# Routed rows turned by VectorE's block transpose instead of TensorE, in a three-layer kernel with a mixture of experts

### Which function is being tuned?

```python
def reference(x, w_qkv, ..., gate_w, w1, w2, shared_w1, shared_w2):
    x = x + attention(layernorm(x), ...)
    x = x + ffn(layernorm(x), gate_w, w1, w2, shared_w1, shared_w2)
    x = x + convolution(layernorm(x), delta, alpha, beta, gamma)
    return x + ffn(layernorm(x), gate_w, w1, w2, shared_w1, shared_w2)

def ffn(x, gate_w, w1, w2, shared_w1, shared_w2):   # w1 (16, 352, 256), w2 (16, 256, 176)
    shared_out = silu_and_mul(xf @ shared_w1.T) @ shared_w2.T
    probs = softmax(xf @ gate_w.T)
    routing_weights, selected = top_k(probs, 6)
    combine = zeros((T, 16)).at[arange(T)[:, None], selected].add(routing_weights)
    act = silu_and_mul(einsum('th,eoh->teo', xf, w1))
    moe_out = einsum('te,tei,ehi->th', combine, act, w2)
    return moe_out + shared_out
```

### What was edited?

For routed items the rows are no longer turned on TensorE and copied out by ScalarE. Two items' rows (256 rows) are loaded together, by four DMAs, one for each quarter a of the partitions: quarter a gets the 64 features 64a to 64a + 63 of all 256 rows, in runs of 256 bytes, where before each row arrived in one run of 1 KB. One VectorE transpose an item, in blocks of 32 x 32, then puts features on the partitions. The order of the features on the partitions is another than before, so the gate and up weights of the routed experts are copied within DRAM into that order once (8 DMAs of whole 1 KB rows) and loaded from the copy; these loads now come at steps n % 4 == 3. Load buffers go from five of one item to three of two. The shared expert's items are turned on TensorE as before. The cost table of the list scheduler is changed for R items too, so the order of the list can differ.

```diff
--- before.py
+++ after.py
@@ -42,6 +42,7 @@
 LAG = 8
 LAGS = 4
 BLOCKS_MAX = 87
+TB = 32
 ROUND = 1.5 * 2.0 ** 23
 SLOTS = []
 
@@ -917,7 +918,7 @@
 
             dve_t = max(dve_t, t + 0.4)
             if item is not None and item[0] != "L":
-                dve_t += 0.44 + (0.08 if item[0] == "S" and item[3] == 0 else 0)
+                dve_t += 0.44 + (0.08 if item[0] == "S" and item[3] == 0 else 0) + (0.16 if item[0] == "R" else 0)
             if split < SPLITS and (n in (FIRST + 2, FIRST + 3) or n > 0 and n % 4 == 2):
                 dve_t += 0.38
                 split += 1
@@ -956,7 +957,7 @@
                 break
             extra = 0.7 if any(w[0] == "ranks" for w in at_pe.get(n, ())) else 0.0
             t = max(t, dve_t - 2.45)
-            t += (0.25 if item and item[0] == "L" else 1.0) + extra
+            t += (0.25 if item and item[0] == "L" else 0.91 if item and item[0] == "R" else 1.0) + extra
             n += 1
 
         while pool_t <= t:
@@ -1001,6 +1002,7 @@
         U32, I32 = mybir.dt.uint32, mybir.dt.int32
         xs = SLOTS
         ys = [nc.dram_tensor(f"ys{i}", (BLOCKS_MAX * P, E), F32, kind="Internal").ap() for i in range(3)]
+        w1_turned = nc.dram_tensor("w1_turned", (P, FM, KE * 2 * P), F32, kind="Internal").ap()
         shared = nc.dram_tensor("ysh", (2, B, NT, P, E), F32, kind="Internal").ap()
 
 
@@ -1020,14 +1022,19 @@
         closes = lambda n: is_r(n) or items[n][0] == "S" and items[n][3] == 1
         late = lambda n: items[n][0] == "S" and items[n][1] in PUT_OFF
         gates = lambda n: items[n][0] == "L" or items[n][0] == "S" and items[n][3] == 0 and items[n][1] not in GATE_FIRST
-        TIX, OIX, RIX, FIX, LIX = ([sum(f(i) for i in range(n)) for n in range(NI + 1)]
-                                   for f in (own_x, closes, is_r, full, gates))
+        pe_turns = lambda n: own_x(n) and not is_r(n)
+        TIX, OIX, RIX, FIX, LIX, PIX = ([sum(f(i) for i in range(n)) for n in range(NI + 1)]
+                                        for f in (own_x, closes, is_r, full, gates, pe_turns))
         XIX = lambda n: TIX[n + 1] - 1
+        SX = lambda n: PIX[n + 1] - 1
         USERS = {}
         for n in range(NI):
             USERS[XIX(n)] = n
         R_ITEMS = [n for n in range(NI) if is_r(n)]
         LAST = {g: max(n for n in range(NI) if items[n][:2] == ("R", g)) for g in range(len(GROUPS))}
+        PAIRS = [n for n in R_ITEMS if items[n][2] % 2 == 0]
+        PAIR = {n: len([k for k in PAIRS if k <= n]) - 1 for n in R_ITEMS}
+        both = lambda n: items[n][2] + 1 < NBK[items[n][1]]
         S_LAST = {q: items.index(("S", q, B - 1, 1)) for q in range(TT)}
         by_time = lambda table: {n: [k for k in table if table[k] == n] for n in set(table.values())}
 
@@ -1043,8 +1050,8 @@
         xn5 = sb("xn5", [P, 5, B, E])
         acc = sb("acc", [P, 3, B, E])
         ysh = sb("ysh_sb", [P, 2, B, E])
-        NXI, NY = 5, 4
-        xin = sb("xin", [P, NXI, E])
+        NXI, NY = 3, 4
+        xin = sb("xin", [P, NXI, 2, E])
         xt = sb("xt", [P, 3, E])
         sg = sb("sg", [P, 2, IH])
         ac = sb("ac", [P, 2, 240])
@@ -1112,7 +1119,7 @@
         EXPERT = psum[0:1, 3, 2 * E - P:2 * E]
 
         names = """const made wh wl taps_in taps_a taps_v taps_d taps_p stat eps root xn lgc sm ex mask rank idx tb tab
-                   t x g sg m a ah al d y link sum1 lags conv silu sum3 more zero minus norm space""".split()
+                   turned t x xd g sg m a ah al d y link sum1 lags conv silu sum3 more zero minus norm space""".split()
         s = {n: sem("f_" + n) for n in names}
         s_stage = [sem(f"f_stage{i}") for i in range(4)]
         s_ws = sem("f_ws")
@@ -1157,13 +1164,22 @@
             def gate_up_rows(i):
                 e, at = EXPERTS[i], 0
                 for c, lo, hi in pieces(e * IH, e * IH + IH):
-                    of = w1[:, c].rearrange("p (k g f) -> p k g f", k=KE, g=2)[:, :, :, lo:hi]
+                    of = (w1 if e >= NX else w1_turned)[:, c].rearrange("p (k g f) -> p k g f", k=KE, g=2)[:, :, :, lo:hi]
                     width = WE + NX if e == NX else WE
                     to = (ws[:, 0:KE * width] if e == NX else w[:, min(e, NX), 0:KE * width]).rearrange("p (k n) -> p k n", k=KE)
                     for k in range(KE):
                         sp.dma_start(to[:, k, 0:WE].rearrange("p (g f) -> p g f", g=2)[:, :, at:at + hi - lo],
                                      of[:, k]).then_inc(s_ws if i < 2 else s_w1, 16)
                     at += hi - lo
+
+            def turn_weights():
+
+                for a in range(P // TB):
+                    for k in range(KE):
+                        lo = (KE * TB * a + TB * k) % P
+                        of = w1[lo:lo + TB, 0:FM].rearrange("p c (k n) -> k p c n", k=KE)[KE * TB * a // P]
+                        to = w1_turned[TB * a:TB * a + TB].rearrange("p c (k n) -> k p c n", k=KE)[k]
+                        sp.dma_start(to, of).then_inc(s["turned"], 16)
 
             def down_rows(i):
                 e, to = EXPERTS[i], stage(i)
@@ -1181,12 +1197,16 @@
 
             def block_rows(n):
                 _, g, i = items[n]
-                r = RIX[n]
+                p = PAIR[n]
+                count = 2 if both(n) else 1
                 if i == 0:
                     sp.wait_ge(s_sc[g], SCATTERED[g])
-                if r >= NXI:
-                    sp.wait_ge(s["t"], XIX(R_ITEMS[r - NXI]) + 1)
-                sp.dma_start(xin[:, r % NXI], xs[g % 3][i * P:i * P + P, :]).then_inc(s_xi[r % NXI], 16)
+                if p >= NXI:
+                    sp.wait_ge(s["xd"], RIX[PAIRS[p - NXI + 1]])
+                of = xs[g % 3][i * P:(i + count) * P, :].rearrange("(j r) (a n) -> a r j n", r=TB, n=KE * TB)
+                for a in range(P // TB):
+                    to = xin[TB * a:TB * a + TB, p % NXI, 0:count].rearrange("r i (c n) -> r (i c) n", n=KE * TB)
+                    sp.dma_start(to, of[a]).then_inc(s_xi[p % NXI], 16)
 
             def block_out(n):
                 m = OIX[n]
@@ -1248,18 +1268,23 @@
             sp.wait_ge(s["taps_d"], 1)
             sp.wait_ge(s["taps_a"], 3)
             load_rows(2)
-            early = 2
+            turn_weights()
+            early = wanted = 2
             SUMS = by_time(SUMS_AT)
             OUTS = by_time({q: POS["conv", q] + 3 if q < NT else POS[("more", q) if q in PUT_OFF else ("rows", q, B - 1)] + 3 for q in range(TT)})
             LOADS_AT = by_time({q: POS["norm", 0, q - 3] + 1 for q in range(3, NT)})
             for n in range(FIRST, END):
                 for i in ([early] if n % 4 == 1 and early < len(EXPERTS) else []):
-                    gate_up_rows(i)
                     down_rows(i)
                     early += 1
+                for i in ([wanted] if n > 0 and n % 4 == 3 and wanted < len(EXPERTS) else []):
+                    if i == 2:
+                        sp.wait_ge(s["turned"], 16 * KE * P // TB)
+                    gate_up_rows(i)
+                    wanted += 1
                 for q in LOADS_AT.get(n, ()):
                     load_rows(q)
-                if 0 <= n + 4 < NI and is_r(n + 4):
+                if 0 <= n + 4 < NI and n + 4 in PAIRS:
                     block_rows(n + 4)
                 if 0 <= n - 5 < NI and closes(n - 5) and not late(n - 5):
                     block_out(n - 5)
@@ -1317,7 +1342,7 @@
                 if b == 0 and q == GROUPS[g][0]:
                     pool.wait_ge(s["idx"], g + 1)
                     if g >= 3:
-                        pool.wait_ge(s["t"], XIX(LAST[g - 3]) + 1)
+                        pool.wait_ge(s["xd"], RIX[LAST[g - 3]] + 1)
                 for k in range(TOPK):
                     at = idx[:, g % 3, local(q, b), k:k + 1]
                     pool.indirect_dma_start(xs[g % 3][0:NBK[g] * P, :], bass.IndirectOffsetOnAxis(at, 0), xn(q)[:, b, :],
@@ -1351,7 +1376,7 @@
         def _(act):
             def high(n):
                 i = XIX(n)
-                act.wait_ge(s["t"], i + 1)
+                act.wait_ge(s["t"], SX(n) + 1)
                 if i >= 3:
                     act.wait_ge(s["g"], USERS[i - 3] + 1)
                 act.activation(xt[:, i % 3], XT, ACT.Copy).then_inc(s["x"], 1)
@@ -1406,7 +1431,7 @@
 
                         for p in [p for p in (*range(4), *range(NT, q + NT)) if p % 5 == (q + NT) % 5][-1:]:
                             act.wait_ge(s_sc[GROUP[p]], SCATTERED[GROUP[p]])
-                            act.wait_ge(s["t"], XIX(S_LAST[p]) + 1)
+                            act.wait_ge(s["t"], SX(S_LAST[p]) + 1)
                 for b in (2 * part, 2 * part + 1):
                     last = act.activation(to[:, b], of[:, b], ACT.Identity, scale=rstd[:, k % 4, b:b + 1], bias=bias[:, k % 4, b:b + 1])
                     last.then_inc(s["norm"], 1)
@@ -1433,7 +1458,7 @@
             for n in range(FIRST, END):
                 if 0 <= n < NI and full(n):
                     silu(n)
```

(35 more changed lines are left out.)

### Where does the old version spend its time?

The page is one execution under the profiler, slowest core; times in us unless marked ns, Lnnn a source line. Parts: engine busy times, 40 slices in busy tenths (PEclk is TensorE's granted clock), DMA queues, the critical chain, the costliest instruction groups (busy, mean ns, idle before and its releaser), DMA issues.

```text
span 2183.9 us, 44148 instructions
## 1 busy us (share of the span) xinstructions
PE 1991.9 (91%) x11870; PEld 1395.1 (64%) x11870; DVE 1419.2 (65%) x3810; ACT 1226.2 (56%) x3036; POOL 1454.2 (67%) x2052
## 2 busy tenths in 40 slices
PE   5888999899885999999999999999999499999995
PEld 4444544544334777777777776777777377777774
DVE  4767788787875776444675787647775164666656
ACT  2565676676754565555566565645656255555542
POOL 1434455454662888888730887888778588858757
PEclk8797898899986999999999999999999799999998
DMA  4296678655606545666654666536656356767633
GB/s 114 37 242 132 194 213 192 157 121 95 119 11 174 178 154 196 203 202 198 190 165 146 192 201 198 182 121 186 196 179 203 112 183 197 223 213 212 194 94 100
DMA packets 262467, 361.47 MB, mean 166 GB/s; under 512 B 51552, under 2 KB 226976, under 8 KB 261536
## 3 DMA queue, kind: packets, MB, share of 16 engines
q1 hardware_dynamic: 224608, 256.35, 41.8%
q0 software_dynamic: 36864, 100.71, 14.4%
q10 hardware_dynamic: 768, 1.57, 0.5%
HBM read 209.34 MB, written 180.22 MB: 178 GB/s over the span
## 4 chain that ended last, share of the span: by engine, by line
PE 53%; POOL 7%; DVE 4%; issue 3%; ACT 1%; DMA 1%; DVEq 0%; SPq 0%; ACTq 0%; POOLq 0%
PE ffn_psum L1761 28%; PE ffn_psum L1790 14%; PE ffn_psum L1770 5%; PE ffn_psum L1729 5%; POOL xs L1323 2%; POOL rows L1338 2%; POOL spaced L1313 2%; PE ffn_psum L1742 0%; DVE ysh_sb L1634 0%; DVE al L1534 0%; DMA xin<-xs 0%; DVE acc L1634 0%; DVE ac L1529 0%; PE ffn_psum L1806 0%; ACT xn L1411 0%
## 5 line engine op out<-in xcount | busy, mean ns | idle before, releaser
L1761 PE MATMUL ffn_psum<-w,xt 128*128 (+1 forms) x2152 | 740.4, 467 | 14.6 <-issue 14.1
L1338 POOL DMA_INDIRECT rows<-ys,idx x384 | 376.4, 980 | 157.7 <-DMA ys<-yo 95.6
L1761 PEld LDWEIGHTS ffn_psum<-w,xt 128*128 128x128 f32 x2152 | 369.2, 192 | 147.7 <-issue 34.5
L1790 PE MATMUL ffn_psum<-wd,ah 128*128 (+1 forms) x1806 | 447.2, 316 | 7.4 <-DVE al L1534 6.1
L1364 ACT ACTIVATE sg<-ffn_psum 128x176 f32<-128x176 f32 x602 | 191.1, 317 | 457.3 <-PE ffn_psum L1761 342.8
L1534 DVE TENSOR_TENSOR al<-ffn_psum,ah 128x256 fp32r<-128x256 f32 x602 | 254.3, 422 | 220.1 <-ACT ah L1371 131.6
L470 DVE TENSOR_TENSOR a<-a 128x1024 f32<-128x1024 f32 (+2 forms) x304 | 328.6, 1105 | 101.1 <-ACT a L366 100.5
L366 ACT ACTIVATE a<-attn_psum 128x1024 f32<-128x1024 f32 (+1 forms) x320 | 290.6, 942 | 127.4 <-PE attn_psum L690 126.8
L1313 POOL TENSOR_TENSOR spaced<-f_ident 128x128 f32<-128x128 f32 x768 | 334.1, 435 | 18.8
L1323 POOL DMA_INDIRECT xs<-xn,idx x288 | 293.0, 1017 | 80.4 <-issue 46.9
L1790 PEld LDWEIGHTS ffn_psum<-wd,ah 128*128 128x128 f32 x1806 | 302.0, 191 | 29.0 <-issue 11.7
(11 more groups left out here) (193 smaller groups left out, 2675.3 us busy)
## 6 DMA issues: line engine op xcount, KB each, us to landing
xin<-xs SPq DMA_DIRECT2D x474, 128.0 KB
ys<-yo SPq DMA_DIRECT2D x474, 128.0 KB
acc<-x SPq DMA_DIRECT2D x24, 512.0 KB
qt<-by_head SPq DMA_DIRECT2D x42, 256.0 KB, 8.7
kt<-by_head SPq DMA_DIRECT2D x42, 256.0 KB, 8.8
xs<-x SPq DMA_DIRECT2D x3, 2944.0 KB, 20.1
by_head<-sq SPq DMA_DIRECT2D x14, 512.0 KB, 5.4
by_head<-cs SPq DMA_DIRECT2D x14, 512.0 KB, 6.8
```

The source lines that it names most:

```text
L1338: pool.indirect_dma_start(rowset(q, b)[:, k, :], None, ys[g % 3][0:NBK[g] * P, :], bass.IndirectOffsetOnAxis(at, 0)).then_inc(s_rows[j % 4 ...
L1761: last = pe.matmul(GU(n)[:, 0:wide], x[:, k * P:(k + 1) * P], of(k), start=k == 0, stop=k == KE - 1)
L1790: last = pe.matmul(Y(m), a[:, part * P:part * P + P], of(i), start=opens and j == 0, stop=closes(n) and j == len(terms) - 1, skip_group_ch ...
```

### How fast was the old version?

| what | value |
|---|---|
| time, median of 3 | 2186.16 us (2178.75 to 2188.24) |
| span of the profiled execution | 2183.9 us |
| PE busy | 1991.9 us, 91% |
| VectorE (DVE) busy | 1419.2 us, 65% |
| ScalarE (ACT) busy | 1226.2 us, 56% |
| GpSimd (POOL) busy | 1454.2 us, 67% |
| chain that ended last | PE 53%, POOL 7%, DVE 4% |
| DMA packets | 262467, of them 51552 under 512 B |
| routed items | first rows turned at 842.9 us, last at 2083.7 us |

### What was predicted before the run?

The prediction took TensorE to set the pace where the change acts, with GpSimd bounding two stretches. Its sum was 2186 - 104 + 20 + 15 + 10 = 2127 us, range 2080 to 2200 us.

### Faster or slower?

Slower: a run takes 4.8% more time than it did.

| what | before | after |
|---|---|---|
| median time | 2182.45 us (4 runs, 2178.61 to 2188.24) | 2286.18 us (4 runs, 2273.42 to 2295.8) |
| profiled span | 2183.9 us | 2282.3 us |
| PE busy | 1991.9 us | 1879.3 us |
| PE not busy in the span | 192.0 us | 403.0 us |

The kernel became slower: the ratio is 1.048, with a 95% interval from 1.0437 to 1.0523. TensorE has 112.6 us less work in the trace and stands idle 211.0 us longer, which gives the 98.4 us by which the profiled span grew. The stretch up to 700 us, which is attention and the start of the next part, holds 17.4 us of that drop in busy time (593.25 against 575.81 us, with 29 fewer matmul records). Part of it is work that starts later: the first gate/up products of the feed-forward part began at 703.5 us instead of 695.6 us. Behind 700 us the busy time fell by 95.2 us and the idle time rose by 193.6 us.

The account below looks back on a forecast made before the run.

Parts of the forecast that it names:

- The saving on TensorE: Between routed items, turning rows leaves TensorE's chain: 0.22 us from each of 474 items, at most 104 us saved.
- bursts: VectorE's ranking and sums, with 0.4 us more per routed item for the transpose, will reach TensorE: 20 us charged.
- rows that arrive late: Routed-row loads leave about three items ahead, now in 512 packets of 256 B an item; some arrive late: 15 us.
- filled DMA engines: Strongest slower case: small packets fill DMA, turns wait on their pair's rows, items take 2.3 us, about 2235 us.
- the 0.75 to 0.95 of the forecast: DMA busy share, rising from 0.6 if a small packet of the routed-row loads takes 20 to 40 ns.
- a longer hole: Before 1720 us TensorE starves 28.9 us during scatters; time won just before partly lengthens that wait: 10 us.
- Reordering the weights: Copying the weights into the new order ends well before the first routed item: 0 us charged.

### Why was the prediction wrong?

**The direction and the range failed.** A gain to 2127 us was forecast, with 2080 to 2200 us as the range; the time was 2286 us. The saving on TensorE came, and was more than given back in three waits for scatters, which the changed list of work starts too shortly before their rows are needed. That is the main cause: TensorE waited 215.5 us for routed rows, where it had waited 29.1 us.

**The saving on TensorE was right.** The forecast took 0.22 us away from each of 474 routed items, 104 us in all. In full stretches an item went from 2.2 to 2.00 us, and behind 700 us TensorE was busy 95.2 us less. The step that sets the pace was read rightly from the chain: products 1.19 and 0.59 us, turn of the activations 0.22 us.

**VectorE's transpose was sized well and cost less than charged.** The forecast took 0.4 us for a transpose and 20 us for bursts. The transpose took 0.437 us, and TensorE's down products waited 11.9 us for VectorE's subtraction, against 4.8 us before: 7 us more, not 20. This is the group on the page of the kernel after (line, engine, operation, tile and shape, count; busy, mean ns; idle before, releaser):

```profile
L1564 DVE STREAM_TRANSPOSE xt<-xin 128x256 f32<-128x256 f32 x474 | 207.3, 437 | 219.7 <-DMA xin<-xs 219.5
```

The Trainium skill, page "VectorE: DVE Perf Modes", section "The three transpose paths", says that VectorE transposes 32 x 32 blocks and not a whole 128 x 128. That is why the change needs loads by quarters and reordered weights. No run here shows what a whole transpose would do.

**The small packets held up almost nothing.** The forecast charged 15 us for rows that arrive late, and named filled DMA engines as the strongest way to a slower kernel. Here are all packets and the hardware queue of the kernel after, 840 to 2180 us (packets, MB, share of 16 engines):

```profile
DMA packets 377587, 231.01 MB, mean 172 GB/s; under 512 B 275648, under 2 KB 356928, under 8 KB 377440
...
q1 hardware_dynamic: 346672, 145.19, 39.1%
```

The packets of the hardware queue rose from 157,920 to 346,672 in the stretch of the routed items, and the mean time of one fell from 47 to 24 ns (39.1% of 16 x 1340 us, over 346,672). The share of the queue went from 36.8% to 39.1%, but that mean takes in the holes, in which no routed rows are loaded. The engine time for the same 145 MB rose by 14% (36.8% of 1250 us, 39.1% of 1340 us). From 1050 to 1250 us, where neither kernel has a hole, the share of the queue went from 39.3% to 49.8% and that of all DMA from 0.57 to 0.71, just under the 0.75 to 0.95 of the forecast. Worked again, its own figures (512 packets of 20 to 40 ns an item for 128 of 47 ns) give 0.13 to 0.45 of 16 x 2.0 us more, so 0.73 to 1.05: its upper end was too low. Of VectorE's 219.5 us of waits for rows, three pieces of 82.2, 94.3 and 39.4 us are the holes; 3.6 us are left for all others. The Trainium skill, page "DMA: Bandwidth & Descriptors", section "Specifications", gives 512 bytes as the smallest transfer at full rate. The trace fits this in part: 256-byte pieces cost 14% more engine time for the same bytes, and only those 3.6 us of waits stand beside it.

**The step that failed is the wait for scatters.** The forecast saw that TensorE starved 28.9 us in one place before 1720 us while GpSimd scattered, and charged 10 us for a longer hole. It left the order of the work as it was: that the change also makes a new list was put at nothing. TensorE now waits in three places, 82.4, 93.7 and 38.4 us, and for turned rows 215.5 us in all, against 29.1 us for rows before. The difference is 186.4 us, out of 193.6 us of idle time that TensorE gained behind 700 us. These rows, before and after, are of a small instruction that stands twice among each routed item's gate/up products; they give the start of the first and of the last:

```profile
L1761 PEldq FUSED_REGOPS  x948: 46/46/46, 846.9 to 2086.6; - x190
...
L1795 PEldq FUSED_REGOPS  x948: 46/46/46, 856.2 to 2176.2; - x190
```

Between the two lie 1239.7 us before and 1320.0 us after, 80.3 us more. That is 186.4 us more waiting and 474 x 0.22 = 104 us less work, to within 2 us. The first of them starts 9.3 us later, and what follows the last takes 8.8 us longer, which gives the 98.4 us. What made the end longer was not followed up.

**Reordering the weights was not free.** The forecast put it at 0, as it ends before the first routed item. But SyncE issues its 8 DMAs ahead of loads of the activations that the first layer norm waits for. Rows of SyncE's timeline, first of the kernel before, then two of the kernel after (start, duration in us):

```profile
681.60 4.24 SPq L1155 DMA_DIRECT2D acc<-x  x2
...
669.76 13.42 SPq L1182 DMA_DIRECT2D w_turned<-w  x8
...
688.66 0.97 SPq L1162 DMA_DIRECT2D acc<-x  x2
```

The 8 issues took 13.42 us and stand in the chain of waits. The loads ahead of them left 4.0 us earlier than before, and the first gate/up products began 7.9 us later, so by these two figures the reordering cost about 12 us.

**GpSimd did not get slower; it started late.** Its busy time was 1454.2 us before and 1449.7 us after, and a scatter took 1.0 us in both. The scatters of group 3 (groups count from 0; 72 scatters, one every 1.6 us, so about 115 us) stand in these windows of 50 us from 1300 to 1500 us (us, busy and count of the scatters, granted clock of TensorE, DMA share, GB/s). The kernel before:

```profile
1300.00:1350.00 50.00, 14.79 (x13) 1.00 0.50 160
1350.00:1400.00 50.00, 28.16 (x29) 1.00 0.62 208
1400.00:1450.00 50.00, 28.61 (x29) 1.00 0.41 147
1450.00:1500.00 50.00, 2.73 (x3) 1.00 0.52 154
```

The kernel after:

```profile
1300.00:1350.00 50.00, 0.00 (x0) 1.00 0.62 174
1350.00:1400.00 50.00, 19.84 (x19) 1.00 0.33 110
1400.00:1450.00 50.00, 29.89 (x31) 0.65 0.21 85
1450.00:1500.00 50.00, 22.67 (x23) 0.53 0.34 109
```

Before, the burst was over by about 1455 us. After, it runs to about 1486 us, some 30 us later, though TensorE goes through its items a tenth faster. From about 1411 to 1493 us TensorE has nothing to do. What held GpSimd stands in its waits, before in 1250 to 2090 us:

```profile
POOL xs L1323 <- DVE idx L1582: 14.9, 2, 8.9
POOL f_rstd L1298 <- DVE f_mv L1512: 11.0, 8, 4.0
```

and after in 1250 to 2180 us:

```profile
POOL rows L1363 <- DVE acc L1662: 88.9, 14, 10.7
POOL f_rstd L1323 <- DVE f_mv L1537: 80.7, 8, 17.4
POOL xs L1348 <- DVE idx L1617: 32.0, 3, 19.8
```

GpSimd waited 201.6 us for results of VectorE (sums of gathered rows, layer-norm statistics, places of the tokens) where it had waited 25.9 us (and 41.1 us for stored results). These results form a ring: gathers feed the sums, the sums feed the statistics, the norms feed the routing, and the routing feeds the scatters.

**VectorE delivered late because the list puts those jobs late.** Each engine does its jobs in an order fixed ahead, each in a given step of the item list. A job listed for a later step comes later, however free the engine is; VectorE was busy 116.8 us of the 145 us from 1250 to 1395 us (81%). The change also alters two costs in the function that makes the list: a routed item costs VectorE 0.16 more and the whole step 0.91 instead of 1.0. The function gives these item numbers:

```
                                       gate logits start, tiles 8 to 15          first routed item, groups 3, 4, 5
before                                 207 228 280 311 341 400 431 459           361 456 547
after (both costs)                     227 263 309 350 383 424 471 512           345 452 547
changed source, both costs taken back  207 228 280 311 341 400 431 459           361 456 547
0.16 alone                             209 236 286 329 357 408 451 477           361 456 547
0.91 alone                             220 244 292 337 357 412 450 474           361 456 547
```

With both costs the second half of the ring is listed 20 to 53 items later, and the routed items that need it up to 16 items earlier, since the shared expert's tile 11 and the logits of tiles 11 and 12 now stand behind the first of group 3.

A group's scatters can start when VectorE has written the places of its tokens, the rows to which they are scattered. The lead is the number of items from the step of that job to the group's first routed item. These are the rows of VectorE's timeline that end that job, before, for group 3:

```profile
1326.20 0.21 DVE L1582 TENSOR_SCALAR idx<-slots 128x96 uint32<-128x96 f32 x1
```

and after, for groups 3, 4 and 5, each with the first turn of the group's rows behind it:

```profile
1366.45 0.21 DVE L1617 TENSOR_SCALAR idx<-slots 128x96 uint32<-128x96 f32 x1
...
1491.92 0.45 DVE L1564 STREAM_TRANSPOSE xt<-xin 128x256 f32<-128x256 f32 x1 [82.16 <-DMA xin<-xs]
...
1683.49 0.21 DVE L1617 TENSOR_SCALAR idx<-slots 128x96 uint32<-128x96 f32 x1
...
1808.69 0.45 DVE L1564 STREAM_TRANSPOSE xt<-xin 128x256 f32<-128x256 f32 x1 [94.31 <-DMA xin<-xs]
...
1965.03 0.20 DVE L1617 TENSOR_SCALAR idx<-slots 128x64 uint32<-128x64 f32 x1
...
2048.40 0.45 DVE L1564 STREAM_TRANSPOSE xt<-xin 128x256 f32<-128x256 f32 x1 [39.41 <-DMA xin<-xs]
```

| group | step of the places, before and after | lead, before and after | after: lead x 2.0 us | after: places to first rows turned | difference | wait of TensorE |
|---|---|---|---|---|---|---|
| 3 | 286, 323 | 75, 22 | 44 us | 125.3 us | 81 us | 82.4 us |
| 4 | 407, 436 | 49, 16 | 32 us | 125.0 us | 93 us | 93.7 us |
| 5 | 465, 524 | 82, 23 | 46 us | 83.2 us | 37 us | 38.4 us |

The lead in the list and the time of a burst give each of the three waits to within 2 us. With the leads of the old list at 2.0 us an item, 150, 98 and 164 us, only group 4 would still wait: an estimate of 27 us from this table, or 39 us from the old hole of 28.9 us and 49 x 0.2 us. So the forecast's 10 us fits the hole of an unchanged list, and 176 to 188 of the 215.5 us are the new list's, by this estimate.

**VectorE's load is the rival, and the trace speaks against it.** VectorE's added 207.3 us (474 transposes) sit in its queue ahead of the jobs of the ring. If they delayed the places of group 3, these would lag behind TensorE's products of the same step. Those products start at 1321.4 us before and at 1361.7 us after, and the places are written 5.0 us later in both; for groups 4 and 5 the lag is 5.6 and 5.8 us before, 3.4 and 3.2 us after. Nor did a slow VectorE hold up the steps: in the stretch with routed items TensorE waited for its other results 11.9 us at the down products and under 5 us elsewhere. What is not shown is how fast the changed kernel would be with the old list, as VectorE's bursts may then reach TensorE more often. The changed kernel with the two cost terms taken back would show it, and should lose most of the 186 us of added waits. The kernel before with only the new costs should gain such waits without any transpose on VectorE. Whole rows of 1 KB would test the small packets, to which the trace leaves 3.6 us of waits. None was tried.

### What carries over to other kernels?

When the engine that sets the pace gets faster, look up which other engine feeds it from a chain of its own, and how much lead that chain has: items between the job that starts a burst and the first item that needs it, times the time of an item, against the length of the burst. Here a lead of 16 to 23 items of 2.0 us stood against the 83 to 125 us that a burst took from the places to the first rows. Where a list is made ahead from estimated costs, new costs change the order of everything, so make both lists, which needs no run, and compare these leads before forecasting a time. A mean share over a trace with new holes hides a rise in the full stretches, so compare the same stretch in both.

### What did the runs show of the hardware?

Pieces of 256 bytes raised the packets of the hardware queue 2.2 times (157,920 to 346,672) for the same 145 MB, and its engine time by 14%. From 1050 to 1250 us its share of 16 DMA engines rose from 39.3% to 49.8% (27,249 packets and 25.08 MB before, 66,684 and 27.62 MB after). The DMA share as a whole rose there by 14 points, from 0.57 to 0.71; the forecast had allowed for 15 to 35.

A hole also costs clock. These windows of the kernel after cover a full stretch, the second hole and the stretch behind it (us, then busy time of PE, PEld, DVE, ACT and POOL, granted clock, DMA share, GB/s):

```profile
1300.00:1390.00 90.00, 86.60 (x490) 66.73 (x489) 70.42 (x251) 47.22 (x138) 40.72 (x58) 1.00 0.44 132
...
1714.00:1806.00 92.00, 2.27 (x14) 1.61 (x12) 0.39 (x2) 1.36 (x4) 79.38 (x114) 0.53 0.20 81
1810.00:1940.00 130.00, 125.46 (x672) 97.79 (x672) 106.96 (x342) 65.08 (x194) 57.78 (x87) 0.96 0.64 178
```

While TensorE had almost nothing to do, the granted clock was 0.53, about its level of 1.2 GHz, and in the full stretches it was 1.00 and 0.96, about 2.4 GHz. The first gate/up products behind the hole, at 1809.93 us, took 2.71 us instead of 1.19 us. Against the 94 us of the hole that is little.
